# Cross attention whose head values accumulate in output order, with row sums by products with ones

## The diff under test

The values are kept in a tile of zeros with 8 used columns in every 32, heads ordered so that unit g takes heads g, g+4, g+8 and g+12. Each product then has 32 columns of weights, and all units of a batch add into one bank, where the result already has the order that the output projection reads. A second set of products, with a tile of ones in the same layout, adds the row sums into another bank. The transposes of values, the copies out of the bank and the copy ahead of the output projection go. The division is made once a batch on 128x256 elements, and the next batch's first product waits for it.

```diff
+ZR = P // 4
+VG, OG = 4 * ZR + XD, ZR + XD
-        v_cur = sb("v_cur", [P, KT, XH, XD + 1])
+        v_cur = sb("v_cur", [P, KT, 4 * VG])
+        ones = sb("ones", [P, 4 * OG])
-        z_aug = sb("z_aug", [P, 2, S])
-        rsum = sb("rsumx", [P, QT, 4])
-        z_n = sb("z_n", [P, QT, XH, XD])
+        rsum = sb("rsumx", [P, S])
...
         @block.gpsimd
         def _(pool):
             pool.sem_inc(x2_done, 1)
+            pool.memset(v_cur[:, :, :], 0.0).then_inc(spread, 1)
+            pool.memset(ones[:, :], 0.0).then_inc(spread, 1)
+            pool.wait_ge(spread, 2)
+            pool.memset(ones[:, :].rearrange("p (g c) -> p g c", g=4)[:, :, 0:XD], 1.0).then_inc(spread, 1)
...
-                        gr = due(u - 1, n, first, last)
-                        if gr is not None:
-                            copy_z(b, gr)
...
+                            for kt in plan.tiles:
+                                own = v_cur[:, kt, :].rearrange("p (g c) -> p g c", g=4)[:, :, 0:4 * ZR]
+                                last_v = nc.scalar.activation(
+                                    own.rearrange("p g (h c) -> p g h c", h=4)[:, :, :, 0:XD],
+                                    v_aug[:, b, kt, :, :].rearrange("p (h g) d -> p g h d", g=4), ACT.Copy)
...
                 def pv_unit(b, u):
                     gr, kt = u // n, plan.tiles[u % n]
                     pe.wait_ge(probs, b * units + u + 1 + 2)
-                    if u % n == 0:
-                        pe.wait_ge(z_copied, b * 4 + gr + 1)
-                    for hh in range(4):
-                        last = nc.tensor.matmul(psx[0][32 * hh:32 * hh + XD + 1, 0:S],
-                                                v_cur[:, kt, 4 * (gr % 4) + hh, :], prob[:, u % 4, hh * S:(hh + 1) * S],
-                                                start=(u % n == 0), stop=(u % n == n - 1))
+                    if u == 0:
+                        pe.wait_ge(z_normed, b + 1)
+                    for bank, src in ((psx[0], v_cur[:, kt, 4 * ZR * (gr % 4):4 * ZR * (gr % 4 + 1)]), (psx[1], None)):
+                        for hh in range(4):
+                            w = ones[:, ZR * (gr % 4):ZR * (gr % 4 + 1)] if src is None else src[:, ZR * hh:ZR * (hh + 1)]
+                            last = nc.tensor.matmul(bank[ZR * hh:ZR * (hh + 1), 0:S], w,
+                                                    prob[:, u % 4, hh * S:(hh + 1) * S],
+                                                    start=(u == 0), stop=(u == -1))
                     last.then_inc(pv_done, 1)
...
                         if u == OUT_STEP and not first:
-                            for q in range(QT):
-                                last = nc.tensor.transpose(psm[:, q * P:(q + 1) * P],
-                                                           z_n[:, q, :, :].rearrange("p h d -> p (h d)"), ident[:, :])
-                            last.then_inc(zn_turned, 1)
-                        gr = due(u - 2, n, first, last_body)
-                        if gr is not None:
-                            turn_z(b, gr)
...
-                def norm_z(b, gr):
-                    dve.wait_ge(z_turned, b * 4 + gr + 1 + 2)
...
+                def norm_z(b):
+                    dve.wait_ge(pv_done, b * units + 4)
+                    nc.vector.tensor_scalar(rsum[:, :], psx[1][:, 0:S], TINY, None, ALU.max).then_inc(norm_chain, 1)
+                    dve.wait_ge(norm_chain, b * 2 - 1)
+                    nc.vector.reciprocal(rsum[:, :], rsum[:, :]).then_inc(norm_chain, 1)
+                    dve.wait_ge(norm_chain, b * 2)
+                    nc.vector.tensor_tensor(z_T[:, :], psx[0][:, 0:S], rsum[:, :], ALU.mult).then_inc(z_normed, 1)
...
-                        if u == OUT_STEP and not first:
-                            dve.wait_ge(zn_turned, b)
-                            nc.vector.tensor_copy(z_T[:, :], psm).then_inc(zn_copied, 1)
-                        gr = due(u - 2, n, first, last_body)
-                        if gr is not None:
-                            norm_z(b, gr)
+                        if u == 1 and not first:
+                            norm_z(b)
```

More of the change, by code:

```diff
@@ L158, in build @@
             mask_T = sb("mask_T", [P, KT, S], BF16, att)
-            v_aug = sb("v_aug", [P, B, KT, XH, XD + 1], scope=att)
+            v_aug = sb("v_aug", [P, B, KT, XH, XD], scope=att)
             x1b = sb("x1b", [P, TILES, D], scope=att)
@@ L479, in _ @@
             pool.memset(neghalf[:, :], -0.5).then_inc(consts_ready, 1)
-            pool.memset(v_aug[:, :, :, :, XD:XD + 1], 1.0).then_inc(consts_ready, 1)
             def body(pl):
@@ L882, in item @@
                         dve.wait_ge(ld_bc, 64)
-                        dve.wait_ge(consts_ready, 2)
+                        dve.wait_ge(consts_ready, 1)
                     n = int(name[1])
@@ L903, in item @@
                     heads = lambda v, t: v.rearrange("p (t h d) -> p t h d", t=t, h=XH)
-                    nc.vector.tensor_tensor(v_aug[:, b, plan.t0:, :, 0:XD].rearrange("p t h d -> p t h d"),
+                    nc.vector.tensor_tensor(v_aug[:, b, plan.t0:, :, :],
                                             heads(bank[:, 0:width], plan.n),
@@ L979, in mixture @@
         g[k] for k in ("x2_n", "ident", "cols", "b2_n", "neghalf", "iota", "ps", "ps2", "psx", "out"))
-    (t_n, t_T, w1_T, w2_T, w1_cur, old, t_copied, w_copied, w1c_ready, out_taken, z_copied, z_normed,
+    (t_n, t_T, w1_T, w2_T, w1_cur, old, t_copied, w_copied, w1c_ready, out_taken, z_normed,
      x2c_copied) = (
         c[k] for k in ("t_n", "t_T", "w1_T", "w2_T", "w1_cur", "old", "t_copied", "w_copied", "w1c_ready",
-                       "out_taken", "z_copied", "z_normed", "x2c_copied"))
+                       "out_taken", "z_normed", "x2c_copied"))
     GATE_COL, B1_COL = 3, 11
@@ L1116, in tensor @@
         pe.wait_ge(out_taken, B + 2)
-        pe.wait_ge(z_copied, 4 * B + 1)
-        pe.wait_ge(z_normed, 4 * B + 1)
+        pe.wait_ge(z_normed, B + 1)
         gates_of(0)
@@ L1275, in cross_and_moe_block @@
         q3_loaded = sem("q3_loaded"); x1b_ready = sem("x1b_ready"); tail_chain = sem("tail_chain")
-        pool_tail = sem("pool_tail"); psum_zeroed = sem("psum_zeroed")
+        pool_tail = sem("pool_tail")
         q3_out = sem("q3_out")
@@ L1286, in cross_and_moe_block @@
         v_ready = sem("v_ready"); col_scores = sem("col_scores"); probs = sem("probs"); pv_done = sem("pv_done")
-        z_copied = sem("zx_copied"); z_turned = sem("z_turned"); z_normed = sem("z_normed")
-        norm_chain = sem("norm_chain"); zn_turned = sem("zn_turned"); zn_copied = sem("zn_copied")
+        spread = sem("spread"); norm_chain = sem("norm_chain"); z_normed = sem("z_normed")
         out_ready = sem("out_ready"); out_taken = sem("out_taken"); var_ready = sem("varx_ready")
@@ L1309, in bodies @@
             body(B, False, False, True)
-        def due(step, n, first, last):
-            gr = step // n - 1
-            return gr if step % n == 0 and (gr >= 0 or not first) and (gr < 0 or not last) else None
         moe = mixture(nc, g, st, sem, locals())
@@ L1398, in _ @@
             act.sem_inc(probs, 2)
-            act.sem_inc(z_copied, 1)
             def take_w(n):
@@ L1422, in exps @@
                     nc.scalar.activation(prob[:, u % 4, :], ps2[u % 2][:, :], ACT.Exp).then_inc(probs, 1)
[L1424 to L1429, removed]
                 def body(b, first, rows, last):
@@ L1434, in body @@
                             exps(b, u)
-                        gr = due(u - 1, n, first, last)
-                        if gr is not None:
-                            copy_z(b, gr)
                         if u == 1 and not last:
                             act.wait_ge(pv_done, b * units + 4)
-                            nc.scalar.activation(v_cur[:, plan.tiles[0]:, :, :].rearrange("p t h d -> p (t h d)"),
-                                                 v_aug[:, b, plan.tiles[0]:, :, :].rearrange("p t h d -> p (t h d)"),
-                                                 ACT.Copy).then_inc(v_ready, 1)
+                            if first:
+                                act.wait_ge(spread, 3)
+                            for kt in plan.tiles:
[3 more added lines that the diff above has]
+                                    v_aug[:, b, kt, :, :].rearrange("p (h g) d -> p g h d", g=4), ACT.Copy)
+                            last_v.then_inc(v_ready, 1)
                         if u == 0 and first:
@@ L1461, in _ @@
         def _(pe):
-            pe.sem_inc(z_turned, 2)
             pe.sem_inc(shift_turned, 1)
@@ L1519, in col_unit @@
                         nc.tensor.matmul(dst, identb[:, :], mask_T[:, kt, :], start=True, stop=False)
-                        last = nc.tensor.matmul(dst, k_op[0:TROWS, b, 4 * gr + hh, kt * P:(kt + 1) * P],
-                                                q_op[0:TROWS, 4 * gr + hh, bass.ds(b * S, S)], start=False, stop=True)
```

(36 more changed lines are left out.)

## The computation

```python
# B, S, D, H = 4, 256, 128, 16 heads of 8; 512 keys
Q = proj(q, Wq, bq); K = proj(k, Wk, bk); V = proj(v, Wv, bv)      # (b, h, s, 8)
scores = jnp.einsum('bhqd,bhkd->bhqk', _rope(Q), _rope(K))
scores = jnp.where(mask, neg, scores)          # mask: the keys below the drawn length
p = jax.nn.softmax(scores, axis=-1)
p = jnp.where(mask, jnp.float32(0.0), p)
out = jnp.einsum('bhqk,bhkd->bhqd', p, V)
out = out.transpose(0, 2, 1, 3).reshape(b, s, d)
return out @ Wo.T + bo                         # then x = layernorm(x + this)
```

## Where the time went without the edit

| | |
|---|---|
| median of 3 runs | 326.92 us |
| the profiled execution's own time | 327.17 us |
| its span in the trace | 325.4 us |
| busy in the span | PE 276.0 us (85%), DVE 174.0 (53%), ACT 162.6 (50%), POOL 88.6 (27%) |
| the clock granted to TensorE, mean of the span | 0.962 |
| from the second block's first product to the last output projection | 186.30 to 247.78 us |
| one DVE pass that adds a 128x256 float32 tile in PSUM to another (L1723) | 424 ns |
| the ones column of v_aug, 256 elements a partition (L480) | one memset, 552 ns |

### One profiled run, no edit

One profiled execution on the slowest core, in us unless ns is written; L12 is line 12 of the kernel. 1 busy time (PEld: TensorE's weight loads), 2 busy tenths in 40 slices (PEclk: granted clock), 3 DMA queues, 4 the chain that ended last, 5 costly groups with the idle time before them and its releaser, 6 DMA issues. The chain is left out here.

```text
span 325.4 us, 7124 instructions
## 1 busy us (share of the span) xinstructions
PE 276.0 (85%) x2200; PEld 207.2 (64%) x2200; DVE 174.0 (53%) x731; ACT 162.6 (50%) x456; POOL 88.6 (27%) x196
## 2 busy tenths in 40 slices
PE   0886899999899997999969495899895999999990
PEld 0754668786677775778658485575554376776680
DVE  0664557466575667655586218375565361334256
ACT  1226587857577584676733112536554643333410
POOL 0013344435244352444522120104334100000003
PEclk9999799999999999999987879999999997999997
DMA  7900100001030110301021000840000000000002
GB/s 217 318 8 2 34 18 0 10 19 35 0 101 8 24 24 24 73 2 44 7 63 37 8 3 24 208 133 6 1 0 6 2 1 2 0 0 0 0 2 64
DMA packets 23357, 12.43 MB, mean 38 GB/s; under 512 B 7346, under 2 KB 23061, under 8 KB 23317
## 3 DMA queue, kind: packets, MB, share of 16 engines
q1 hardware_dynamic: 22066, 11.38, 13.1%
q10 hardware_dynamic: 1254, 0.60, 0.6%
HBM read 10.18 MB, written 1.70 MB: 37 GB/s over the span
## 5 line engine op out<-in xcount | busy, mean ns | idle before, releaser
L488 POOL TENSOR_TENSOR prob<-prob,rinv 128x128 f32<-128x128 f32 x64 | 25.6, 399 | 108.8 <-DVE rinv L850 108.8
L539 ACT ACTIVATE prob<-prob,nmax 128x128 f32<-128x128 f32 x64 | 25.5, 398 | 34.3 <-DVE nmax L845 34.0
L490 POOL TENSOR_TENSOR prob<-prob,rinv 128x256 f32<-128x256 f32 x64 | 39.2, 613 | 0.0
L1195 DVE SCALAR_TENSOR_TENSOR k_op<-pd,comb,k_op 128x128 f32<-128x128 f32 x64 | 18.0, 343 | 33.8 <-PE pd L1107 33.8
L629 PE MATMUL ps<-x_T,big 128*128 (+1 forms) x128 | 31.6, 386 | 3.5 <-ACT ctx_T L569 1.9
L843 DVE CUSTOM_DVE_ANT_0 prob<-pd,causal 128x128 f32<-128x128 f32 x64 | 18.3, 285 | 29.1 <-issue 15.0
L1107 PEld LDWEIGHTS pd<-k_op 128*128 128x128 f32 x256 | 29.8, 192 | 3.4 <-issue 3.3
L541 ACT ACTIVATE prob<-prob,nmax 128x256 f32<-128x256 f32 x64 | 31.7, 496 | 0.0
L1107 PE MATMUL pd<-k_op 128*128 (+1 forms) x256 | 29.9, 275 | 0.0
L629 PEld LDWEIGHTS ps<-x_T,big 128*128 128x128 f32 x128 | 22.6, 190 | 8.3 <-ACT ctx_T L569 3.2
L245 DVE TENSOR_REDUCE nmaxx<-ps 128x4 f32<-128x512 f32 x32 | 21.2, 687 | 11.3 <-PE ps L237 10.3
(11 more groups left out here) (216 smaller groups left out, 587.1 us busy)
## 6 DMA issues: line engine op xcount, KB each, us to landing
q_op<-q_parts_d SPq DMA_DIRECT2D x12, 192.0 KB
big<-in_L_ffn_w SPq DMA_DIRECT2D x4, 512.0 KB, 7.2
k_op<-k_parts_d SPq DMA_DIRECT2D x36, 32.0 KB
q_parts_d<-q_parts SPq DMA_DIRECT2D x4, 192.0 KB, 2.1
y_T<-in_L_attn_Q SPq DMA_DIRECT2D x2, 256.0 KB, 4.3
z_T<-in_L_attn_K ACTq DMA_DIRECT2D x2, 256.0 KB, 4.8
x_n<-in_x SPq DMA_DIRECT2D x2, 256.0 KB, 6.4
big<-in_L_attn_V SPq DMA_DIRECT2D x1, 512.0 KB, 7.3
```

Source lines behind the costliest of these rows:

```text
L488: nc.gpsimd.tensor_tensor(prob[:, s, 0:P], prob[:, s, 0:P], rinv[:, s, 0:1].broadcast_to((P, P)), ALU.mult)
L490: nc.gpsimd.tensor_tensor(prob[:, s, P:3 * P], prob[:, s, P:3 * P], rinv[:, s, 1:2].broadcast_to((P, S)), ALU.mult).then_inc(prob_ready, 1)
L539: nc.scalar.activation(prob[:, s, 0:P], prob[:, s, 0:P], ACT.Exp, scale=-1.0, bias=nmax[:, s, 0:1], accum_out=rsum[:, s, 0:1])
```

## Forecast, written ahead of the run

The prediction took TensorE to set the time where the change acts. Its terms, 3 - 3 + 7 + 1.5 + 2, gave about +10.5 us, so 337.5 us, with 332.5 to 341 as the range.

## On the chip

The edit cost 3.1% of the run time.

The changed kernel took 337.78 us (median of 4 runs, 335.95 to 338.48), the kernel before 327.35 us on the same chip. The ratio is 1.0312, with a 95% interval of 1.0262 to 1.0362: slower by about 10 us. The profiled execution has a span of 336.2 us and a mean granted clock of 0.947, where before it was 325.4 us and 0.962.

A forecast was written before the change was run, and what follows sets the result against it.

The forecast's parts named there:

- Each of 16 units takes 0.2 us longer: TensorE's units: a second set of four products, 0.43 to 0.55 us, replaces turns of 0.28 us; about +3 us.
- The transposes of all heads and the copy behind them go: Before the output projection: turn and copy go, with a shorter wait for tokens; about -1 us in each of three batches.
- TensorE waits for the division: Next batch's first value product: TensorE stalls about 2 us in batches 2 and 3, about 3 in batch 1; +7 us.
- The last pass grows by 1.5 us because the division holds up the mean squares: Last pass: the division delays the mean squares and with them the last residual; +1.5 us.
- The memsets at the start of the block hold TensorE up by 2 us: Block start: GpSimd writes 2176 + 544 elements a partition before splitting the row maxima; +2 to +3 us, taken as 2.
- The way to the other side: Whole kernel: cheap reciprocal, overlapping ones products and hidden memsets give about 321 us; faster by over 0.5% had chance 0.05.

## Looking back

### Why the prediction was right, and which of its steps failed

The forecast was 337.5 us, in a range of 332.5 to 341, and the kernel took 337.8 us, against 327.35 us before. The main cause of the measured outcome is the division: it was made in twelve small passes per batch beside TensorE's work, and is now one reciprocal of 128x256 elements, 1754 ns long, between a batch's last value product and the next batch's first. With this reciprocal alone left out the kernel took 329.5 us, and in the trace 10.3 of the 11.1 us from the first value product to the end came back. The mechanism was forecast; that the number fits to 0.3 us is luck in part, since one step that failed and one that was missing nearly cancel.

Step by step:

- Each of 16 units takes 0.2 us longer, +3 us. Held. A second set of four products with ones costs 0.45 us and the turn that it replaces cost 0.28; a unit went from 1.81 to 1.99 us, 2.9 us in all. With the ones products cut to 16 columns in 12 units, a unit took 1.61 us and the kernel 334.5 us.
- The transposes of all heads and the copy behind them go, -3 us over three batches. Held in sum. With the reciprocal left out, batch 2 took 9.16 us from the product of the row maxima ahead of its first scores to the turn of the tokens, against 9.20 before, and batch 3 8.91 from there to the next turn, against 9.73, though four units add 0.7 us to each and a wait of 0.2 us is left; so about 0.9 and 1.7 us went. Batch 1, reckoned alike, took 14.50 us against 13.38, with a wait of 0.77 us and four units that are 0.24 us longer each (3.89 against 3.65 us): about 0.6 us went there, 3.2 us in all.
- TensorE waits for the division, +7 us. Held: 2.56 + 1.89 + 1.89 = 6.3 us. The reciprocal had been sized at 1.9 us from 161 ns at 2 elements and 203 ns at 8, and took 1.75 us, or 6.3 ns for each element between 8 and 256. The Trainium skill, page "VectorE: DVE Perf Modes", section "First, the fixed hardware budget", says that the reciprocal is an iterative division with a repeat count of 8. An estimate by that page, 8 cycles at its 0.96 GHz for each element, would be 2.1 us; the trace has 1.75 us, and the trace decides.
- The last pass grows by 1.5 us because the division holds up the mean squares. Held: from its first value product to the experts' first product it went from 10.5 to 12.3 us, and with the reciprocal left out it took 11.1 us. TensorE waited 0.90 us there for the divided values, where it had waited 0.52 us for their copy, and 0.86 us for tokens, where it had not waited. The order of VectorE's work has more weight than this step gave it. With the banks freed before the reciprocal the kernel took 333.6 us and TensorE waited 0.94 us for tokens in batches 2 and 3; with the mean squares moved ahead of the reciprocal too, both waits went and it took 330.3 us.
- The memsets at the start of the block hold TensorE up by 2 us. This step failed. They took 1.91, 0.23 and 0.12 us, not 5: a contiguous memset takes 0.88 ns an element, where the one memset in the trace before, 552 ns for 256 elements that lie 36 bytes apart, has 2.2; and the tile of ones has 160 elements a partition, not 544. The row maxima were split by 189.63 us, and TensorE came for them at 189.78 without a wait. That is 3.7 us after the block's first product; in two of the other kernels, with the same memsets, TensorE reached that point after 3.0 us, and waited 0.54 and 0.66 us.
- The granted clock. This step is missing from the forecast. After the idle time in batch 1 TensorE ran at 0.50 until about 225.5 us, and again from 235.7 to 238.9 in batch 2. With 16 spare products in each wait, and the wait itself left as it was, the clock stayed at 1.00 and the two batches took 2.4 and 1.3 us less, 3.7 us. The two levels seen, 0.50 and 1.00, are 1.2 and 2.4 GHz. The Trainium skill, page "TensorE: Matmul & The Clock Gate", section "Why this matters for your kernels", warns against idle gaps between bursts of matmuls because the engine comes back at the lower clock. It means longer gaps than these: here the clock fell with 2.56 and 1.89 us in batches 1 and 2 and stayed at 1.00 with 1.89 us in batch 3, and the measurement decides.

By the measured sizes the sum is 2.9 - 3.2 + 6.3 + 1.8 + 3.7 + 0 = 11.5 us, against 11.6 us between the first value product and the experts' first product (47.4 us before, 59.0 after); the last pass's 1.8 us hold two of the 16 longer units, so the terms overlap by some 0.4 us. The forecast sum of 10.5 us came out close because a cost that isn't there (memsets, 2 us) stood in for one that was left out (the clock, 3.7 us). The way to the other side, 321 us, asked for a reciprocal as cheap as an ordinary pass, ones products that overlap with the value products, and memsets that hide. Only the last came true: the reciprocal took 1754 ns where an ordinary pass takes 424, and the ones products added 0.45 us a unit. Even without any reciprocal the kernel, at 329.5 us, is 1% slower than before.

### What to carry to other kernels

Gathering small passes into one wide one saves instructions, not time, where the cost is by element. Here the reciprocal got eight times as many elements, since each sum now stands once for every value dimension, and its total went from 3.2 to 7.0 us while it moved onto the path. When a producer must wait for a bank, read the bank out first and do the long arithmetic from SBUF; and look at what else stands behind that arithmetic in its engine's order, for that is the next wait. A wait of 2 us in the middle of TensorE's work can cost more than its length, by the clock after it: here 3.7 us came on top of 6.3 us of waits, behind two of the three.

### What the runs showed of the hardware

- A reciprocal of float32 on VectorE takes 161 ns for 2 elements a partition, 203 for 8 and 1754 for 256; other passes over 256 elements took 424 ns from PSUM.
- Four more products of 256 float32 columns with 32 columns of weights each, written to four groups of 32 partitions, cost 0.45 us: four products with 9 columns of weights gave way to the next work after 0.55 us, eight with 32 columns after 1.00 us.
- The clock after idle times of 2.56, 1.89 and 1.89 us, each behind dense work, was 0.50 at once, 0.50 after 1.4 us and 1.00. With the ones products cut to 16 columns it was 0.50 at once after the first wait (2.56 us), 1.00 after the second (1.90) and fell to 0.50 after the third (1.91). What picks between them wasn't tried.
- The start of the second block, the same in all these kernels, took 17.8 us to the first value product after the change and 20.8 us in the trace with the banks freed early, where the clock was at 0.50 from 196 to 202 us. The edits come later in the program, and nothing in these traces says why the clock differed; it hides 3 us of a gain if whole spans are compared.
